# Selective-scan, attention and expert kernel on eight cores: the C product on VectorE, other copies and norms moved, tables of order redrawn

## The diff under test

- `cmul` goes from GpSimd to VectorE (`stC` in the table of VectorE is now the C product, `stC` in that of GpSimd still the sum).
- The input x comes in two loads, and its first norms are done for each half.
- ScalarE takes the norm that feeds the scan (`norm`), the two norms after attention (`attnorm`), the copy of the rows of B and C (`bc`) and a middle part of the queries (`qmid`). The last part of the queries is made by VectorE or GpSimd.
- In the first half of the tokens the causal mask is added by a TensorE product in the scores; GpSimd masked the exponentials before. The router's bias is added by VectorE.
- The orders of all engines are redrawn. In SyncE's, all 16 loads of B and C stand ahead of the store and loads of the bias table, which stand among the reloads of the expert weights. GpSimd's `pads` for layer 1, which wait for the load `rest`, come after `klast:0,1`; SyncE's `rest` is issued earlier among the weights. TensorE's and ScalarE's tables are left out here.

```diff
 ORDER = {
     "SP": """
-        weights:0,1 weights:0,3 weights:0,2 weights:0,0 weights:0,4 weights:0,7 weights:0,5 rest weights:0,6 bias:0
-        bcw bcl:0 bcl:2 bcl:1 bcl:3 bcl:4 bcl:5 bcl:6 bcl:7 bcl:8 bcl:9 bcl:10 bcl:11 bcl:12 bias:6 bcl:13 bias:7,1
-        bias:7,2 bias:7,3 bias:7,0 bcl:14 bcl:15 weights:1,0 weights:1,1 weights:1,2 weights:1,3 weights:1,4
+        weights:0,3 weights:0,7 weights:0,2 weights:0,4 weights:0,6 bias:0 rest weights:0,0 weights:0,5 weights:0,1
+        bcw bcl:2 bcl:0 bcl:1 bcl:3 bcl:4 bcl:5 bcl:6 bcl:7 bcl:8 bcl:9 bcl:10 bcl:11 bcl:12 bcl:13 bcl:14 bcl:15
+        weights:1,0 weights:1,1 bias:6 weights:1,2 bias:7,3 bias:7,1 bias:7,0 bias:7,2 weights:1,3 weights:1,4
         weights:1,5 weights:1,6 weights:1,7 upd:1,0 upd:1,1
     """,
...
     "POOL": """
-        consts norm residual ystart klast:0,0 pads klast:0,1 bias:1 bias:11 unit:0,0 unit:0,1 unit:0,2 unit:0,3
-        unit:0,4 unit:0,5 unit:0,6 unit:0,7 bias:13 unit:0,10 unit:0,11 attout:0,0 cmul:0 stC:0 cmul:1 cmul:2
-        unit:0,14 unit:0,15 stC:1 stC:2 cmul:3 unit:0,18 unit:0,19 cmul:4 stC:3 cmul:5 unit:0,22 unit:0,23 cmul:6
-        stC:4 cmul:7 stC:5 stC:6 stC:7 cmul:8 stC:8 cmul:9 stC:9 cmul:10 attout:0,1 stC:10 cmul:11 stC:11 cmul:12
-        stC:12 cmul:13 stC:13 cmul:14 stC:14 cmul:15 stC:15 norm1:0 klast:1,0 norm1:1 klast:1,1
+        consts norm:0 norm:1 klast:0,0 q2:0,1 residual klast:0,1 bias:1 bias:11 pads ystart unit:0,10 unit:0,11
+        stC:0 unit:0,14 unit:0,15 attout:0,0 stC:1 unit:0,18 unit:0,19 stC:2 stC:3 unit:0,22 unit:0,23 stC:4 stC:5
+        stC:6 bias:13 stC:7 stC:8 attout:0,1 stC:9 stC:10 stC:11 stC:12 stC:13 stC:14 stC:15 norm1:0 q2:1,0
+        klast:1,0 norm1:1 q2:1,1 klast:1,1
     """,
...
-        turn:0,1,0 max:0,12 max:0,13 out:0,0,2 out:0,0,3 max:0,14 bias:2 attout:0,0 bc:0 max:0,15 attnorm:0
-        mparts:0,1,1 max:0,16 max:0,17 max:0,18 max:0,19 max:0,20 mparts:0,1,2 turn:0,1,1 dt turn:0,1,2 stB:0 stB:1
-        stB:2 max:0,21 max:0,22 scan:0 max:0,23 scan:1 scan:2 route:0,0 mparts:0,1,3 out:0,1,0 stB:3 wts:0,0
-        turn:0,1,3 scan:3 stB:4 scan:4 b2:0 stB:5 add:0,0,0 out:0,1,1 add:0,0,1 scan:5 stB:6 scan:6 stB:7 out:0,1,2
-        scan:7 out:0,1,3 stB:8 bias:4 scan:8 stB:9 scan:9 stB:10 bias:5,0 scan:10 add:0,0,2 bias:5,1 attout:0,1
-        stB:11 add:0,0,3 scan:11 attnorm:1 add:0,0,4 stB:12 add:0,0,5 scan:12 stB:13 scan:13 add:0,0,6 route:0,1
-        add:0,0,7 wts:0,1 stB:14 stB:15 scan:14 b2:1 scan:15 add:0,1,0 upd:0,0 add:0,1,1 norm1:0 normal1:0 add:0,1,2
...
+        zeros norm:0,0 norm:0,1 norm:1,0 bvec rates norm:1,1 norm:2 qk:0,0 kres:0,0 projv:0,0 q2:0,0 qk:0,1 kres:0,1
+        projv:0,1 max:0,0 max:0,1 mparts:0,0,0 max:0,2 max:0,3 turn:0,0,0 max:0,4 mparts:0,0,1 max:0,5 turn:0,0,1
+        mparts:0,0,2 dt turn:0,0,2 max:0,6 max:0,7 out:0,0,0 mparts:0,0,3 max:0,8 out:0,0,1 max:0,9 stB:0 turn:0,0,3
+        max:0,10 max:0,11 max:0,12 max:0,13 max:0,14 max:0,15 max:0,16 max:0,17 max:0,18 max:0,19 max:0,20 max:0,21
+        mparts:0,1,0 mparts:0,1,1 out:0,0,2 stB:1 max:0,22 turn:0,1,0 max:0,23 turn:0,1,1 mparts:0,1,2 mparts:0,1,3
+        out:0,0,3 stB:2 scan:0 turn:0,1,2 stC:0 turn:0,1,3 scan:1 scan:2 attout:0,0 stC:1 stC:2 out:0,1,0 stB:3
+        scan:3 route:0,0 stC:3 out:0,1,1 stB:4 out:0,1,2 scan:4 wts:0,0 stC:4 stB:5 scan:5 stB:6 stC:5 scan:6 stC:6
+        bias:12 b2:0 stB:7 out:0,1,3 add:0,0,0 scan:7 stB:8 stC:7 scan:8 add:0,0,1 stB:9 stC:8 attout:0,1 scan:9
+        bias:2 stC:9 add:0,0,2 stB:10 add:0,0,3 scan:10 stB:11 stC:10 scan:11 add:0,0,4 route:0,1 stC:11 wts:0,1
+        add:0,0,5 stB:12 add:0,0,6 scan:12 b2:1 stC:12 add:0,0,7 stB:13 bias:4 stB:14 add:0,1,0 scan:13 bias:5,0
+        stC:13 stB:15 bias:5,1 scan:14 scan:15 stC:14 stC:15 add:0,1,1 add:0,1,2 add:0,1,3 upd:0,0 norm1:0 normal1:0
+        own:0 add:0,1,4 projv:1,0 qk:1,0 kres:1,0 route:1,0 gate:0 add:0,1,5 add:0,1,6 wts:1,0 max:1,0 max:1,1
...
-                sync.dma_start(xcur[:], d["x"].rearrange("(a p) d -> p a d", p=P)).then_inc(x_loaded, 16)
+                def load_x(a):
+                    sync.dma_start(xcur[:, tiles(0, a), :], d["x"][half(a), :].rearrange("(a p) d -> p a d", p=P))\
+                        .then_inc(x_loaded[a], 16)
+
+                load_x(0)
                 sync.dma_start(front[:], d["front"]).then_inc(front_loaded, 16)
+                load_x(1)
...
-                def turn_hh():
-                    pe.wait_ge(hh_ready, 1)
-                    turn_tiles(O_BANK, [a_tok[:, i, :] for i in range(NT)], hT_ps)
+                def turn_hh(a):
+                    pe.wait_ge(pool_const, 2)
+                    pe.wait_ge(hh_ready, a + 1)
+                    if a:
+                        pe.wait_ge(hT_ready, 1)
+                    for i in range(HT * a, HT * (a + 1)):
+                        ins = nc.tensor.transpose(ps[:, O_BANK, tile(i)], a_tok[:, i, :], ident[:])
+                    ins.then_inc(hT_ps, 1)
...
                     bank, q = ring_bank(("unit", 0, u)), queries(0, a)
+                    if a == 0:
+                        for j in (0, 1):
+                            o = ps[:, bank + j, :].rearrange("p (c t) -> p c t", t=P)[:, 0:3:2, :]
+                            nc.tensor.matmul(o, mask_q[:], ident_bf[:].unsqueeze(1).to_broadcast([P, HT, P]),
+                                             start=True, stop=False, skip_group_check=True)
                     for kt, c, w in blocks(0, a, part):
                         for j in (0, 1):
                             r = rows_of(j)
                             ins = nc.tensor.matmul(ps[:, bank + j, c:c + w], stack0[r, t, 0, tile(kt)],
-                                                   stack0[r, t, 1, q.stop - w:q.stop], start=True, stop=True,
+                                                   stack0[r, t, 1, q.stop - w:q.stop], start=a != 0, stop=True,
                                                    skip_group_check=True)
                     ins.then_inc(s2_ps[0], 1)
...
-                def turn_hh():
+                def turn_hh(a):
                     act.wait_ge(front_loaded, 16)
-                    act.wait_ge(hT_ps, 1)
-                    nc.scalar.activation(hT[:], ps[:, O_BANK, :], ACT.Identity, bias=B1, scale=G1)\
+                    act.wait_ge(hT_ps, a + 1)
+                    nc.scalar.activation(hT[:, half(a)], ps[:, O_BANK, half(a)], ACT.Identity, bias=B1, scale=G1)\
                         .then_inc(hT_ready, 1)
+
+                def norm():
+
+                    act.wait_ge(xn_scale, 1)
+                    for i in range(NT):
+                        ins = nc.scalar.activation(xn0[:, i, :], xcur[:, i, :], ACT.Identity, bias=shift0[:, i:i + 1],
+                                                   scale=rstd0[:, 0, i:i + 1])
+                    ins.then_inc(xn_ready, 1)
+
+                def attention_norm(a):
+                    act.wait_ge(rstd_ready[2 + a], 2)
+                    for i in range(HT * a, HT * (a + 1)):
+                        ins = nc.scalar.activation(flat_tok[:, i, :], a_tok[:, i, :], ACT.Identity, bias=shift[:, i:i + 1],
+                                                   scale=rstd[:, i:i + 1])
+                    ins.then_inc(h2_ready, 1)
...
+                def queries_middle(l, a):
+                    act.wait_ge(q_ready[l], a + 1)
+                    nc.scalar.copy(qpart[1][:, queries(l, a)], q32[l]).then_inc(q_mid[l], 1)
+
+                def b_and_c():
+                    act.wait_ge(bcd_ps, 1)
+                    nc.scalar.copy(bc_rows, ps[0:2 * N, BC_BANK, :]).then_inc(bc_ready, 1)
...
-                def norm():
+                def norm(a):
 
                     pool.wait_ge(pool_const, 2)
-                    pool.wait_ge(var_ready[0], 1)
-                    nc.gpsimd.tensor_tensor(rank[:, 1, :], rank[:, 0, :],
-                                            minus_half[:], ALU.pow).then_inc(rstd_ready[0], 1)
+                    pool.wait_ge(var_ready[a], 1)
+                    nc.gpsimd.tensor_tensor(rstd0[:, :, tiles(0, a)], ve0[:, :, tiles(0, a)],
+                                            minus_half[:].rearrange("p (n a) -> p n a", n=2)[:, :, tiles(0, a)],
+                                            ALU.pow).then_inc(rstd_ready[a], 1)
...
+                def queries_last(l, a):
+                    pool.wait_ge(q_mid[l], a + 1)
+                    qs = queries(l, a)
+                    nc.gpsimd.tensor_tensor(qpart[2][:, qs], q32[l], qpart[1][:, qs], ALU.subtract)\
+                        .then_inc(q_last[l][a], 1)
...
-                        rsqrt(2 + a, tiles(0, a))
+                        sl = tiles(0, a)
+                        rsqrt(2 + a, sl)
+                        pool.wait_ge(rstd_ready[2 + a], 1)
+                        nc.gpsimd.tensor_tensor(shift[:, sl], shift[:, sl], rstd[:, sl], ALU.mult)\
+                            .then_inc(rstd_ready[2 + a], 1)
...
-                def state_c(m):
-
```

(112 more changed lines are left out.)

146 lines of the change are left out of this document (67 added, 79 removed).

## The program it belongs to

```python
xn = _layernorm(x, axis=-1)
xp = xn @ Wx.T
Bm, Cm, delta = xp[..., :N], xp[..., N:2 * N], softplus(xp[..., 2 * N:])      # N = 16 states
def step(h, inp):
    dt, bt, ct, xt = inp
    dA = jnp.exp(dt[:, None, :] * A[None, :, None])
    h = dA * h + dt[:, None, :] * bt[:, :, None] * xt[:, None, :]
    y = jnp.einsum('bnh,bn->bh', h, ct) + D * xt
    return (h, y)
s = y @ Wout.T
g = _silu(block(xn))        # ln, attention with 16 heads of 8, causal; ln, router, 8 experts with gelu
x = x + s * g               # and layer 1 starts from the norm of this x
# layer 1: scores = q k * scale + pos_bias (at valid offsets), softmax, gate, experts
```

## Baseline

| | before |
|---|---|
| time, median of 3 | 255.98 us |
| the profiled execution: its own time | 255.92 us |
| span of its slowest core (core 7) | 254.1 us |
| spans of cores 0 to 7 | 253.2, 247.1, 251.4, 240.9, 250.6, 239.9, 251.5, 254.1 us |
| PE busy | 209.8 us (83%) |
| VectorE (DVE) busy | 167.0 us (66%) |
| ScalarE (ACT) busy | 155.4 us (61%) |
| GpSimd (POOL) busy | 82.4 us (32%) |
| chain that ended last, shares of the span | PE 40%, issue 20%, POOL 19%, DVE 6%, DMA 5% |

### Profiler output for the unedited kernel

How to read it: one execution, slowest core, us unless ns; L and a number is a source line. 1 busy time by engine, 2 the same in 40 slices (tenths; PEclk the granted TensorE clock), 3 DMA queues, 4 the chain that set the end, 5 groups by cost and what they waited for, 6 DMA issues and landing times.

```text
span 254.1 us, 4988 instructions; the slowest of 8 cores (239.9 to 254.1 us)
## 1 busy us (share of the span) xinstructions
PE 209.8 (83%) x1777; PEld 156.4 (62%) x1777; DVE 167.0 (66%) x420; ACT 155.4 (61%) x282; POOL 82.4 (32%) x100
## 2 busy tenths in 40 slices
PE   0799799999998497767898930499999999999794
PEld 0465353444674254647786820499987899888584
DVE  5471667879999893899976008156448773348954
ACT  5327164677996485773875810046776796767772
POOL 4340346622029599679753004510101001000000
PEclk9999999999997769998999985579999999999999
DMA  6999200002905965986999983035262000000000
GB/s 110 206 296 238 81 30 3 1 3 35 227 0 82 127 85 138 117 115 68 148 106 220 254 274 102 0 77 173 84 170 82 0 4 4 0 0 3 3 10 13
DMA packets 13018, 23.42 MB, mean 92 GB/s; under 512 B 1282, under 2 KB 2186, under 8 KB 12994
## 3 DMA queue, kind: packets, MB, share of 16 engines
q1 hardware_dynamic: 12994, 23.10, 43.5%
HBM read 22.86 MB, written 0.24 MB: 91 GB/s over the span
## 4 chain that ended last, share of the span: by engine, by line
PE 40%; issue 20%; POOL 19%; SPq 7%; DVE 6%; DMA 5%; ACT 1%; POOLq 0%; DVEq 0%
PE ps L854 12%; POOL ssm L1166 8%; POOL ssm L1158 7%; PE ps L829 6%; PE ps L741 4%; SPq L549 4%; PE ps L659 3%; DMA stack_mem<-scr_bc 3%; PE ps L764 3%; DMA odd_core<-in_odd_core 3%; POOL probs_all L1134 2%; SPq L548 2%; PE ps L662 2%; DVE ssm L1336 2%; PE ps L825 2%
## 5 line engine op out<-in xcount | busy, mean ns | idle before, releaser
L854 PE MATMUL ps<-w2s,mid 128*128 128x128 f32 x384 | 55.9, 290 | 1.8 <-DVE acc L1486 1.8
L854 PEld LDWEIGHTS ps<-w2s,mid 128*128 128x128 f32 x384 | 50.3, 201 | 6.0 <-issue 3.8
L1158 POOL TENSOR_TENSOR ssm<-ssm,stack_mem 128x512 f32<-128x512 f32 x16 | 22.2, 1390 | 46.0 <-DVE ssm L1429 46.0
L1018 ACT ACTIVATE mid<-ps,rest 128x256 f32<-128x256 f32 x64 | 27.8, 473 | 10.1 <-PE ps L854 5.7
L1422 DVE TENSOR_TENSOR stack_mem<-stack_mem,xnT 128x512 f32<-128x512 f32 x16 | 16.9, 1063 | 23.6 <-DMA stack_mem<-scr_bc 23.6
L825 PE MATMUL ps<-h2T,w1s 128*128 128x256 f32 x128 | 31.9, 392 | 0.0
L1329 DVE TENSOR_REDUCE maxq<-ps 128x2 f32<-128x256 f32 (+3 forms) x32 | 24.8, 817 | 7.8 <-PE ps L701 7.7
L825 PEld LDWEIGHTS ps<-h2T,w1s 128*128 128x128 f32 x128 | 23.6, 195 | 4.0 <-issue 0.9
L1166 POOL TENSOR_TENSOR ssm<-ssm 128x512 f32<-128x512 f32 x16 | 25.3, 1582 | 1.1
L962 ACT ACTIVATE probs_all<-ps 128x768 f32<-128x768 f32 (+1 forms) x24 | 20.2, 877 | 5.3 <-PE ps L729 5.3
L1429 DVE TENSOR_TENSOR_SCAN ssm<-ssm,stack_mem 128x512 f32<-128x512 f32 x16 | 23.3, 1460 | 0.2
(11 more groups left out here) (213 smaller groups left out, 346.1 us busy)
## 6 DMA issues: line engine op xcount, KB each, us to landing
stack_mem<-scr_bc SPq DMA_DIRECT2D x16, 512.0 KB, 8.3
w1s<-in_w SPq DMA_DIRECT2D x16, 256.0 KB, 5.8
w2s<-in_w SPq DMA_DIRECT2D x16, 256.0 KB, 7.0
bias_kT<-scr SPq DMA_DIRECT2D x4, 1024.0 KB, 17.8
rest<-in_rest SPq DMA_DIRECT2D x1, 472.0 KB
front<-in_front SPq DMA_DIRECT2D x1, 309.0 KB, 4.6
bias_kT<-in_pos_biasT SPq DMA_DIRECT2D x1, 289.0 KB
xcur<-in_x SPq DMA_DIRECT2D x1, 256.0 KB, 3.5
```

What stands on the lines that cost most here:

```text
L854: ins = nc.tensor.matmul(ps[:, out_bank(l, a, e), tile(i)], mid[:, m + P * i:m + P * (i + 1)], w2s[:, e, ft, :], start=(ft == 0 and i == 0 ...
L1018: nc.scalar.activation(mid[:, m:m + HW], ps[:, bank, 0:HW], ACT.Gelu, bias=b1c[:, n:n + 1], scale=1.0).then_inc(mid_ready[0], 1)
L1158: nc.gpsimd.tensor_tensor(h, h, bc_buf[:, m % BC_BUFS, 1, :], ALU.mult).then_inc(c_used, 1)
```

## Expected

The prediction took the state scan to bound the kernel: 256 - 14 (bias queue) - 3 (pads, `rest`) + 9 (C product) - 2 (hand-over) = 246 us, then perhaps 1 us for TensorE: 245 us, 8 times in 10 between 238 and 254 us.

## Timing with the edit

New time over old: 0.9187, so faster.

The kernel after took 236.31 us (median of 4 runs, 234.53 to 238.29) beside 256.74 us for the kernel before (median of 4, 255.12 to 257.7). The ratio is 0.9187, with a 95% interval of 0.9096 to 0.9278: 20.4 us less. On another chip it was 234.87 us, ratio 0.9199 (0.9001 to 0.9397). In some executions the cores of one die, or of both, show a lower TensorE clock and take longer; they are left out of the ratios, and of the profiled executions of experiments 1 and 2, where this befell the die of cores 4 to 7, cores 0 to 3 alone are read.

The account below looks back on a forecast made before the run.

Parts of the forecast that it names:

- About 14 us come off the path: Before the scan's last two states: rows of B and C no longer queue behind four bias-table loads, about 14 us saved.
- I leave 9 us of it on the path: In the scan: VectorE gains 17 us of C product for 16 states, partly hidden by row waits; 9 us added.
- less 2 us for the hand-over: In the scan: GpSimd's 22.2 us of products leave a serial hand-over, worth about 2 us.
- It sheds norms and copies, about 3 us: On VectorE: norms and copies leave it, about 3 us by estimate.
- I count 3 us: Ahead of the last key part: GpSimd's pads and the wait for `rest` go, 3 us saved.
- Perhaps 1 us: At the scan's end: TensorE arrives with more of the experts done, perhaps 1 us saved.
- The rival: VectorE bounds with the whole 17 us; late bias table delays layer 1's maxima some 5 us; 258 us, no separate chance.

Follow-up runs that it names:

- experiments 1 and 2: Kernel before with only the bias table's store and loads moved behind the B and C rows, 251.21 us; kernel before with only the C product on VectorE, 259.05 us.

## Looking back

### Why the prediction was wrong in size and right in direction

The main cause of the measured 20.4 us is that the scan of layer 0 ends 18 us earlier (the copy of its output starts at 144.0 us instead of 162.1 us, medians of the cores). Its larger part, 11 to 13 us, is that the scan no longer waits for rows queued behind the bias table; the smaller is that it no longer runs its C product through GpSimd, and starts a little earlier. The other part of the gain is 5 us behind the scan (84.6 us instead of 89.5 us).

- **"About 14 us come off the path" with the bias loads behind the rows: right in its cause, 1 to 3 us too large.** With that one change of order, cores 0 to 3 had the copy at 149.1 us in the median against 159.8 us before (8 cores: 162.1 us), so 11 to 13 us. The longest wait for a row went from 14.73 us to 1.65 us in the kernel after.
- **"I leave 9 us of it on the path", the C product on VectorE, less 2 us for the hand-over: this is the step that failed, in its sign.** The prediction took the product at the B product's mean of 1063 ns and added it. It took 812 ns, and the operations around it took less time too. With the product alone put back on GpSimd in the kernel after, VectorE's busy sum was 159.3 us instead of 163.4 us (medians of the cores), so 12.8 us of products cost it 4.1 us; on the slowest cores the scans took 25.4 us instead of 21.2 us and the waits for rows 9.6 us instead of 1.6 us; the copy came at 153.2 us instead of 144.0 us, and the ratio was 0.935 instead of 0.919. Two effects are in this, and no run tells their shares apart. GpSimd's product was one more serial step of each state, and it freed the row buffers late. And VectorE's operations took longer beside GpSimd's: on the 8 cores of the kernel before 70 of the 128 B products began while GpSimd had an instruction running, and 64 of these ended 0.5 to 0.7 us after that instruction did, up to 1.76 us long; the 58 that began while GpSimd was idle took 0.66 to 0.69 us. Two lines of the timeline of VectorE before, core 7, show the second effect on the same B product:

```profile
101.95 1.67 DVE L1422 TENSOR_TENSOR stack_mem<-stack_mem,xnT 128x512 f32<-128x512 f32 x1 [1.54 <-DMA stack_mem<-scr_bc]
...
112.56 0.66 DVE L1422 TENSOR_TENSOR stack_mem<-stack_mem,xnT 128x512 f32<-128x512 f32 x1
```

  When the first began, GpSimd had a sum running (101.80 to 103.06 us). When the second began, GpSimd had been idle since 111.15 us; its next product began at 112.71 us and then was the slow one, 1.63 us instead of the 1.27 us that the two before it took. The Trainium skill, page "SBUF — State Buffer", section "SBUF: two separate sides", says that VectorE and GpSimd contend for one shared port pair under an exclusive lock: a VectorE operation with two SBUF inputs and a GpSimd one that reads SBUF block each other, and the one that starts first has the pair for its whole length. The trace agrees: 1.67 us for the VectorE operation that came second, 0.66 us for the one that came first.
- **"It sheds norms and copies, about 3 us": too small for VectorE's busy sum.** With the product left on GpSimd the rest of the change took it from 169.3 to 159.3 us, in the medians of the cores, and 7 us of these 10 lie ahead of the first scan.
- **How much of the 18 us is the product's** depends on what else is there. Added to the bias table's move on the orders of before it brought 2 us (copy at 147.3 instead of 149.1 us); taken out of the kernel after it cost 9 us, in orders drawn for the product on VectorE, so the 9 us may be more than the product alone is worth. The last 3 us (147.3 to 144.0 us) lie in the norms, copies, mask and redrawn orders together. They were not taken apart, but 2.4 us of them are there before the scans begin: the first scan starts at 71.7 instead of 74.1 us.
- **"I count 3 us" for the pads and the wait for `rest`: about twice what came.** The wait is gone from the chain, but the first scan started only 1.6 us earlier (71.7 us instead of 73.3 us, medians of the cores), and no run has this move alone.
- **"Perhaps 1 us" behind the scan: too small, it was 5 us.** TensorE is nearly always busy in that stretch (79.05 us of 85). The new order puts ten more second-product steps ahead of the scan's end: 192 matmuls of that kind are left behind it instead of 232, 28.5 us instead of 34.1 us. This could have been read in the two kernels, by counting the steps behind `sout` in TensorE's tables.
- **The rival, "the bias table makes layer 1's maxima wait some 5 us more", did not come; a danger beside it is avoided by the new orders.** In the kernel after VectorE waited at most 3.0 us for it on any core of two profiled executions. The load order of after on TensorE's order of before, with the C product on VectorE, gave the scan's gain (copy at 147.3 us) and lost it all again, but by another wait than the rival's: TensorE waited 9.7 to 17.0 us for an expert's weights behind 4 MB of bias table, and the ratio was 1.0095 (1.0033 to 1.0157).

The terms as measured, for the median core: 13 us for the queue, 2 us for the product on top of it, 3 us for the rest of the scan, 5 us behind it, 23 us in all. They compare profiles from different chips; the two profiles of the kernel after, on two chips, differ by 0.1 us in the copy and by 1.0 us behind it. The slowest core of each profile gained 20.2 us (254.1 to 233.9 us), because it was a different core and a late one in the kernel after.

### What to carry to other kernels

Work that goes from GpSimd to VectorE shouldn't be added at the duration that rows show under contention: read the same operation where the other engine is idle, count what its neighbours get back, and ask which buffers it frees and which hand-overs it takes away. In a queue issued in order, a transfer moved back makes room for what was behind it, but its new place counts as well: look at what waits ahead of it there, what stands behind it, and when the consumers ask for either. Behind a join, such as the end of this scan, count the steps that the busiest engine still has: here ten steps fewer went with a stretch 5 us shorter.
